# Row loads moved to ScalarE's DMA queue, first weight loads held, two staging blocks fewer, new orders on every engine

## The edit

`OWN_STAGE` goes from 6 to 4, so that only the softmax ring serves as extra staging, and the waits that guarded the other two places go. Seven weight loads of layer 0 wait for a TensorE job each. Row loads 2 to 13 and `rin` are issued by ScalarE; all but one of the row loads write 112 partitions and not 128. All five orders are new, banks included; the cut below has all of SyncE's and the start of three others.

```diff
-OWN_STAGE = 6
+OWN_STAGE = 4
+START_AFTER = {("w", 0, "sa_k", 0): ("v", 0, 0, 0), ("w", 0, "sa_k", 1): ("v", 0, 0, 4), ("w", 0, "sa_q", 1): ("v", 0, 1, 4),
+               ("w", 0, "sa_v", 0): ("qk", 0, 0), ("w", 0, "ca_k", 0): ("qk", 0, 1), ("w", 0, "sa_v", 1): ("qk", 0, 3),
+               ("w", 0, "ca_k", 1): ("qk", 0, 5)}
 PE_WORDS = (
-    "v.0.0.2:0 v.0.0.4:1 v.0.1.4:2 v.0.0.0:3 v.0.1.5:4 turn.0.0:5 v.0.0.5:0 turn.0.1:1 v.0.0.1:6 v.0.0.3:5 qk.0.0:1 "
-    "qk.0.3:7 qk.0.1:3 qk.0.2:6 qk.0.5:1 qk.0.4:3 qk.0.7:5 qk.0.6:7 ss.0.0:2 ss.0.1:6 ss.0.2:4 sv.0.1.1:0 sv.0.0.1:1 "
+    "v.0.0.0:0 v.0.0.4:1 v.0.0.2:2 turn.0.0:0 v.0.1.4:3 v.0.1.5:2 turn.0.1:4 v.0.0.1:5 v.0.0.3:0 v.0.0.5:1 qk.0.0:2 "
+    "qk.0.1:0 qk.0.3:2 qk.0.2:0 qk.0.5:3 qk.0.7:0 ss.0.0:4 qk.0.4:2 qk.0.6:3 sv.0.0.0:1 ss.0.1:2 ss.0.2:6 ss.0.3:4 "
...
 DVE_WORDS = (
-    "ctx.0 wl.0.ca_v.0 ctx.1 stat.0.0 wl.0.ca_v.1 cen.0.0 stat.0.1 norm.0.0 cen.0.1 norm.0.1 wl.0.sa_q.0 turn.0.0 "
+    "ctx.0 wl.0.ca_v.0 ctx.1 stat.0.0 cen.0.0 wl.0.ca_v.1 v.0.0.0 norm.0.0 stat.0.1 v.0.0.2 cen.0.1 norm.0.1 "
...
 POOL_WORDS = (
-    "pow.0.0 pow.0.1 bias.0.0 wl.0.ca_k.0 wl.0.sa_v.1 wl.0.ca_k.1 bias.0.1 pow.1.0 pow.1.1 bias.1.0 wl.1.ca_v.1 "
+    "pow.0.0 bias.0.0 pow.0.1 bias.0.1 wl.0.sa_v.1 wl.0.ca_k.1 pow.1.0 pow.1.1 wl.0.ca_o.1 wl.1.ca_v.1 bias.1.0 "
...
 SP_WORDS = (
-    "ctx.0 w.0.ca_v.0 ctx.1 w.0.ca_v.1 x rows.0 w.0.sa_q.0 w.0.sa_k.0 w.0.ca_k.0 w.0.sa_k.1 w.0.sa_q.1 cols "
-    "w.0.sa_v.0 w.0.sa_v.1 w.0.ca_k.1 rows.1 rows.2 w.0.sa_o.0 w.0.sa_o.1 w.0.ca_q.0 w.0.ca_q.1 w.0.ca_o.0 "
-    "w.0.ca_o.1 w.1.ca_v.0 w.1.ca_v.1 w.0.ff_1.0 w.0.ff_1.1 w.0.ff_2.0 w.0.ff_2.1 w.1.sa_q.0 w.1.sa_q.1 w.1.ca_k.0 "
-    "rows.3 w.1.ca_k.1 w.1.sa_k.0 w.1.sa_k.1 rows.4 w.1.sa_v.0 w.1.sa_v.1 w.1.sa_o.0 rows.5 w.1.sa_o.1 w.1.ca_q.0 "
...
+    "ctx.0 w.0.ca_v.0 ctx.1 w.0.ca_v.1 x rows.0 rows.1 w.0.sa_q.0 w.0.sa_k.0 w.0.sa_k.1 w.0.sa_q.1 w.0.sa_v.0 "
+    "w.0.ca_k.0 w.0.sa_v.1 cols w.0.ca_k.1 w.0.sa_o.0 w.0.sa_o.1 w.0.ca_q.0 w.0.ca_q.1 w.0.ca_o.0 w.0.ca_o.1 "
+    "w.1.ca_v.0 w.1.ca_v.1 w.0.ff_1.0 w.0.ff_1.1 w.0.ff_2.0 w.0.ff_2.1 w.1.sa_q.0 w.1.sa_q.1 w.1.ca_k.0 w.1.ca_k.1 "
+    "w.1.sa_k.0 w.1.sa_k.1 w.1.sa_v.0 w.1.sa_v.1 w.1.sa_o.0 w.1.sa_o.1 w.1.ca_q.0 w.1.ca_q.1 w.1.ca_o.0 w.1.ca_o.1 "
...
-    stages = [P[:, :, :].rearrange("p r n -> p (r n)")[:, n * BLK:(n + 1) * BLK] for n in range(4)]
-    stages += [VC[:, 1, 2 * BLK:3 * BLK], kT[:, :, :].rearrange("p f t -> p (f t)")[:, HP * T2 - BLK:HP * T2]]
+    stages = [P[:, :, :].rearrange("p r n -> p (r n)")[:, n * BLK:(n + 1) * BLK] for n in range(OWN_STAGE)]
     stages += [stage[:, n, :] for n in range(STAGES)]
...
+    def load_rows(eng, e):
+
+        n = 128 if e == EVENTS - 1 else T
+        eng.dma_start(RW[0:n, e % 2, :, :].rearrange("p k d -> p (k d)"), rows_in[e:e + 1, :].broadcast_to([n, 3 * D])) \
+            .then_inc(rows_loaded[e % 2], 16)
...
                 elif kind == "w":
                     n = W_AT[job[1:]]
+                    if job in START_AFTER:
+                        ahead = START_AFTER[job]
+                        sp.wait_ge(ready[ahead[0]], PE_NTH[ahead])
                     if stage_use(n) > 1:
                         sp.wait_ge(w_split[stage_of(n)], stage_use(n) - 1)
                     sp.dma_start(stages[stage_of(n)], weights[n]).then_inc(stage_in[stage_of(n)], 16)
                 elif kind == "rows":
-                    e = job[1]
-                    if e >= 2:
-                        sp.wait_ge(ln_xn, max(DVE_NTH["norm", e - 2, b] for b in range(B)))
-                        sp.wait_ge(bias_added, max(POOL_NTH["bias", e - 2, b] for b in range(B)))
-                    sp.dma_start(RW[:, e % 2, :, :].rearrange("p k d -> p (k d)"),
-                                 rows_in[e:e + 1, :].broadcast_to([128, 3 * D])).then_inc(rows_loaded[e % 2], 16)
...
+                    load_rows(sp, job[1])
...
-                if kind == "ctx":
+                if kind == "rows":
+                    e = job[1]
+                    act.wait_ge(ln_xn, max(DVE_NTH["norm", e - 2, b] for b in range(B)))
+                    act.wait_ge(bias_added, max(POOL_NTH["bias", e - 2, b] for b in range(B)))
+                    load_rows(nc.scalar, e)
+                elif kind == "rin":
...
```

More of the change, by code:

```diff
@@ L487, in _ @@
                 elif kind == "rows":
-                    e = job[1]
-                    if e >= 2:
-                        sp.wait_ge(ln_xn, max(DVE_NTH["norm", e - 2, b] for b in range(B)))
-                        sp.wait_ge(bias_added, max(POOL_NTH["bias", e - 2, b] for b in range(B)))
-                    sp.dma_start(RW[:, e % 2, :, :].rearrange("p k d -> p (k d)"),
-                                 rows_in[e:e + 1, :].broadcast_to([128, 3 * D])).then_inc(rows_loaded[e % 2], 16)
-                elif kind == "rin":
-                    sp.wait_ge(ready["p"], PE_NTH["p", L - 1, 2 * HP - 1])
-                    sp.dma_start(RI.rearrange("p k d -> p (k d)"),
-                                 rows_in[EVENTS + 1:EVENTS + 2, 0:2 * D].broadcast_to([T, 2 * D])).then_inc(in_rows, 16)
+                    load_rows(sp, job[1])
                 elif kind == "store":
@@ L845, in exp_heads @@
                 if job[:2] == ("ss", 0):
-                    for n in range(4):
+                    for n in range(OWN_STAGE):
                         await_block(act, *WEIGHTS[n][1:])
@@ L857, in _ @@
                     o = ps[:, bank, :]
-                if kind == "ctx":
+                if kind == "rows":
[4 more added lines that the diff above has]
+                elif kind == "rin":
+                    act.wait_ge(ready["p"], PE_NTH["p", L - 1, 2 * HP - 1])
+                    nc.scalar.dma_start(RI.rearrange("p k d -> p (k d)"),
+                                        rows_in[EVENTS + 1:EVENTS + 2, 0:2 * D].broadcast_to([T, 2 * D])).then_inc(in_rows, 16)
+                elif kind == "ctx":
                     b = job[1]
@@ L877, in _ @@
                     act.wait_ge(ready[kind], PE_NTH[job])
-                    if l == 0 and hp >= 3:
-                        await_block(act, *WEIGHTS[5][1:])
                     nc.scalar.activation(qT[:, hp, :], o[:, 0:T2], ACT.Copy, scale=-SCALE)
@@ L937, in _ @@
                     act.wait_ge(ready[kind], PE_NTH[job])
-                    if (l, b) == (0, 1) and n >= 4:
-                        await_block(act, *WEIGHTS[4][1:])
                     copy(VC[0:KC, b, vc:vc + 512], o[0:KC, :]).then_inc(freeing(job), 1)
@@ L1050, in _ @@
                     dve.wait_ge(ready[kind], PE_NTH[job])
-                    if l == 0 and hp >= 3:
-                        await_block(dve, *WEIGHTS[5][1:])
                     nc.vector.tensor_scalar(qT[:, hp, :], o[:, 0:T2], -SCALE, None, ALU.mult)
@@ L1114, in _ @@
                     dve.wait_ge(ready[kind], PE_NTH[job])
-                    if (l, b) == (0, 1) and n >= 4:
-                        await_block(dve, *WEIGHTS[4][1:])
                     nc.vector.tensor_copy(VC[0:KC, b, vc:vc + 512], o[0:KC, :]).then_inc(freeing(job), 1)
```

## What the kernel has to compute

```python
for i in range(4):
    h = ln(x, ln1_g[i], ln1_b[i])
    q, k, v = split(h @ w_qkv[i])
    x = mha(heads(q), heads(k), heads(v)) @ w_sa_o[i] + b_sa_o[i] + x
    h = ln(x, ln2_g[i], ln2_b[i])
    q = h @ w_q[i]
    k, v = split(context @ w_kv[i])
    x = mha(heads(q), heads(k), heads(v)) @ w_ca_o[i] + b_ca_o[i] + x
    h = ln(x, ln3_g[i], ln3_b[i])
    x = gelu(h @ w_ff1[i] + b_ff1[i]) @ w_ff2[i] + b_ff2[i] + x
tok = context @ W_proj + b_proj
routed = softmax(einsum('bnd,bsd->bns', x, tok) / 16) @ tok
ps_n, in_n = ln(x, g_state, beta_state), ln(routed, g_input, beta_input)
u, r = sigmoid([ps_n, in_n] @ W_u + b_u), sigmoid([ps_n, in_n] @ W_r + b_r)
cand = tanh([r * ps_n, in_n] @ W_n + b_n)
return ln((1 - u) * x + u * cand, g_out, beta_out)
```

## Baseline

| what | value |
|---|---|
| median of 3 runs | 535.82 us (535.15 to 537.71) |
| profiled execution, its own time | 535.71 us |
| span of its slowest core (all cores) | 533.6 us (527.9 to 533.6) |
| busy: TensorE, VectorE, ScalarE, GpSimd | 95%, 73%, 64%, 30% of the span |
| weight load into a staging block | 3.8 us from issue to landing (median of 78) |
| rounding of a block on ScalarE | 1071 ns (mean of 78) |
| low part on VectorE, on GpSimd | 1238 ns a block; 785 ns for each of four pieces |
| row load | 384 KB, 5.1 us to landing (median of 14) |

### One profiled run, no edit

One profiled execution on the slowest core, in us unless ns is written; L12 is line 12 of the kernel. 1 busy time (PEld: TensorE's weight loads), 2 busy tenths in 40 slices (PEclk: granted clock), 3 DMA queues, 4 the chain that ended last, 5 costly groups with the idle time before them and its releaser, 6 DMA issues.

```text
span 533.6 us, 12545 instructions; the slowest of 8 cores (527.9 to 533.6 us)
## 1 busy us (share of the span) xinstructions
PE 504.5 (95%) x4260; PEld 436.6 (82%) x4260; DVE 388.8 (73%) x775; ACT 340.5 (64%) x893; POOL 158.3 (30%) x217
## 2 busy tenths in 40 slices
PE   1999999999899999999999999999999999999983
PEld 1888887879897877889988988788998878789963
DVE  3659879796557869986648777987648758876686
ACT  3679487864439657776537758875559648773431
POOL 0170130434014244242534413341344044003130
PEclk9999999999899999999999999999999999999998
DMA  8535443321433213321343132431341323200200
GB/s 225 196 109 148 135 144 120 110 80 41 149 109 119 75 50 115 120 80 41 111 148 120 54 118 56 152 119 41 94 155 61 120 79 109 72 2 1 88 1 18
DMA packets 15118, 51.83 MB, mean 97 GB/s; under 512 B 1808, under 2 KB 2032, under 8 KB 15056
## 3 DMA queue, kind: packets, MB, share of 16 engines
q1 hardware_dynamic: 15056, 51.03, 30.1%
HBM read 50.79 MB, written 0.23 MB: 96 GB/s over the span
## 4 chain that ended last, share of the span: by engine, by line
PE 81%; DVE 7%; issue 4%; DMA 3%; POOL 2%; ACT 1%; DVEq 0%; SPq 0%; POOLq 0%; ACTq 0%
PE ps L567 11%; PE ps L734 9%; PE ps L553 8%; PE ps L758 8%; PE ps L555 7%; PE ps L554 7%; PE ps L594 5%; PE ps L595 5%; PE ps L600 5%; PE ps L657 3%; DMA stage<-weights 2%; PE ps L574 2%; PE ps L582 2%; PE ps L581 2%; PE ps L573 2%
## 5 line engine op out<-in xcount | busy, mean ns | idle before, releaser
L529 POOL TENSOR_TENSOR w_low<-stage,w_high 128x256 fp32r<-128x256 f32 x152 | 114.2, 785 | 170.8 <-ACT w_high L840 166.8
L849 ACT ACTIVATE probs<-ps,minus_max 112x112 f32<-112x112 f32 (+1 forms) x258 | 116.2, 497 | 30.6 <-DVE minus_max L1067 27.4
L840 ACT ACTIVATE w_high<-stage 128x1024 fp32r<-128x1024 f32 x78 | 83.0, 1071 | 29.0 <-DMA stage<-weights 19.8
L516 POOL TENSOR_TENSOR rstd<-var_eps,minus_half 112x1 f32<-112x1 f32 x30 | 21.5, 716 | 178.3 <-DVE var_eps L985 178.3
L1067 DVE TENSOR_REDUCE minus_max<-ps 112x2 f32<-112x750 f32 x64 | 58.0, 931 | 11.7 <-PE ps L734 11.2
L567 PE MATMUL ps<-ident,probs 112*125 112x112 f32 (+1 forms) x518 | 63.7, 270 | 2.6 <-DVE probs L1085 1.3
L567 PEld LDWEIGHTS ps<-ident,probs 112*125 112x125 f32 (+1 forms) x518 | 59.7, 175 | 7.4 <-issue 5.4
L594 PE MATMUL ps<-hT_high,w_high 128*128 128x224 f32 x256 | 64.4, 277 | 0.7 <-issue 0.5
L595 PE MATMUL ps<-hT_high,w_low 128*128 128x224 f32 x256 | 63.8, 275 | 0.0
L849 ACT ACTIVATION_READ_ACCUMULATOR probs<-ps,minus_max 112x1 f32 x258 | 60.7, 238 | 0.0
L1001 DVE TENSOR_TENSOR w_low<-stage,w_high 128x1024 fp32r<-128x1024 f32 x40 | 49.4, 1238 | 15.1 <-ACT w_high L840 15.1
(11 more groups left out here) (134 smaller groups left out, 1077.0 us busy)
## 6 DMA issues: line engine op xcount, KB each, us to landing
stage<-weights SPq DMA_DIRECT2D x78, 512.0 KB, 3.8
event_rows<-rows SPq DMA_DIRECT2D x14, 384.0 KB, 5.1
probs<-weights SPq DMA_DIRECT2D x4, 512.0 KB, 9.5
values<-ctx_t SPq DMA_DIRECT2D x2, 376.0 KB, 5.5
values<-weights SPq DMA_DIRECT2D x1, 512.0 KB, 12.6
kT<-weights SPq DMA_DIRECT2D x1, 512.0 KB, 13.2
X<-x SPq DMA_DIRECT2D x1, 224.0 KB, 8.7
values<-rows SPq DMA_DIRECT2D x1, 224.0 KB, 4.2
```

Source lines behind the costliest of these rows:

```text
L529: last = nc.gpsimd.tensor_tensor(WL[:, slot_of(n), cc], stages[stage_of(n)][:, cc], WH[:, slot_of(n), cc].bitcast(F32), ALU.subtract)
L840: return nc.scalar.activation(o, i, ACT.Copy)
L849: last = nc.scalar.activation(p, s, ACT.Exp, bias=least, scale=scale, accum_out=total)
```

## Timing with the edit

Faster: a run takes 0.58% less time than it did.

The changed kernel took 533.32 us (median of 15 runs, 532.54 to 534.52) where the kernel before took 536.72 us beside it: a ratio of 0.9942, 95% interval 0.9927 to 0.9956, some 3.1 us less.

A forecast was written before the change was run, and what follows sets the result against it. The prediction took TensorE, busy 95% of the span, to bound the kernel. Its terms: 535.8 - 3 (stall) - 1.4 (orders) + 1 (held loads, lost stages) = 532.4 us, with a range of 526 to 539.

The forecast's parts named there:

- its largest term: Weight load behind a row load that waits for GpSimd's bias addition: moving row loads to ScalarE's queue saves about 3 us.
- orders: TensorE's short waits between 100 and 300 us, 4.3 us in all: a third, 1.4 us, counted as gained.
- head: Start, 10.8 us without a matmul, not shortened; layer 0's weights later through held loads and two lost stages, charged 1 us.
- tail: End of the kernel, 11.2 us idle: rests on a serial chain that the change does not shorten.
- stall: Weight load of 6.61 us behind a waiting row load; TensorE's 1.43 us idle plus about 1.7 us of clock, about 3 us gone.
- the main term: About 3 us saved once no weight load stands behind a bias addition in SyncE's in-order queue.
- The way to the other side: Held loads delay the first output projection's weights; TensorE waits some 4 us, loses clock: 540 us; slower by over 0.5%: 0.18.

## Looking back

### Why the prediction came out as it did

The forecast was 532.4 us, 3.4 us less; 3.1 us less were measured. The sum held, but its largest term was credited to the wrong thing, and it is in part luck that the sum held: the orders gave more than forecast, and head and tail took it back. The table has the mean of the eight cores of the profiled executions, whose sum is the 2.1 us that these lie apart. Norm e is again VectorE's last write of the rows of layer norm e, counted from 0; norm 2 opens layer 0's feed-forward, norm 3 layer 1's self-attention and norm 4 its cross-attention, and the last stage begins with TensorE's first matmul of the final score.

| term | stretch | forecast | traces |
|---|---|---|---|
| head | start to norm 2 | +1 us | +1.7 us |
| stall | norm 2 to norm 4 | -3 us | -2.7 us |
| orders | norm 4 to the last stage | -1.4 us | -2.6 us |
| tail | last stage | 0 | +1.5 us |

**The main cause.** TensorE no longer waits in layer 1 for evictions that stand in ScalarE's list behind the rounding of a late weight block. From norm 2 to norm 4 the cores take 59.6 us instead of 62.3 us, 2.7 us less, and TensorE is busy without a break, at full clock, between 140 and 150 us. To free the weight load was not enough. With the row loads issued by ScalarE and all else as before, the kernel took 537.0 us, a ratio of 0.9997: no gain. With the same move and two roundings placed later in ScalarE's list it took 534.1 us (0.9956), and the stretch 59.7 us. In the changed kernel ScalarE still waits 7.8 us for weight blocks between these norms on the slowest core, up to 3.3 us at once, but no wait of TensorE for an eviction follows from it. Under the new orders, which also put two of GpSimd's bias additions ahead of a low part, the stretch from norm 2 to norm 3 stayed short even with the row loads at SyncE's old places (18.8 us; 20.7 before). Whether the later roundings would do without the move was not tried.

**The stall, and the step that failed.** The prediction found the right stall: a row load that waits for GpSimd's bias addition stands ahead of a weight load, ScalarE waits for that load, and TensorE for the eviction behind it. In the kernel before:

```profile
139.74 1.06 ACT L840 ACTIVATE w_high<-stage 128x1024 fp32r<-128x1024 f32 x1 [3.39 <-DMA stage<-weights]
...
141.43 0.34 PE L553 MATMUL ps<-w_high,g_high 128*112 128x256 f32 x1 [1.93 <-ACT values L840]
```

The prediction's 1.43 us are the part of this wait that lies behind 140 us; the whole is 1.93 us, and some clock. The step that failed is "With the row loads on ScalarE's queue no weight load stands behind a bias addition, so about 3 us go". The first half came true, and the load went out earlier, as the stretch from norm 2 to norm 3 shows (20.7 to 18.2 us with the move alone). The second half did not follow, because the next limit was as near: with the move alone ScalarE then waited 6.29 us for a block two further on, which the ring of two staging blocks could not load sooner, with an eviction right behind it, and TensorE waited 2.14 us; the stretch from norm 3 to norm 4 grew from 41.6 to 43.7 us. The prediction had named ScalarE's in-order queue as the place where the load was waited for, but had not looked at the job that comes next in it.

The Trainium skill's page "TensorE: Matmul & The Clock Gate", in its paragraph on engine queue depths (section "Architectural detail: the array is 16× 32×32, not 1× 128×128"), says that ScalarE's queue is a strict first-in first-out one. The trace of the kernel with the move alone agrees: a bank that was ready for the last 2.9 of the 6.29 us was evicted only behind the rounding.

**The orders.** The prediction counted 1.4 us from short waits between 100 and 300 us, a third of 4.3 us. These 4.3 us still held 0.5 us of the stall; without it the idle time there went from 3.8 to 3.0 us on the slowest core. Over the eight cores TensorE's idle time from norm 4 to the last stage went from 3.0 to 1.9 us, so as idle time the term was of about the right size. The stretch itself fell by 2.6 us, from 315.3 to 312.7 us, and no run shows what the other 1.5 us are; with the row loads moved and the two roundings later, but the old orders otherwise, it took 316.1 us, so they come with the rest of the change. What the term left out is that the orders also hold the second half of the main term.

**The head.** The prediction charged 1 us for the held loads and the lost staging blocks. Norm 2 did come 1.7 us later, but the holds are not the reason: without them norm 0 stays at 18.6 us and norm 2 at 126.6 us (16.6 and 125.2 before the change, 18.9 and 126.9 with it). In the changed kernel's slowest core the first row load takes its place beside a second one and the two land 12.0 and 12.7 us after their issue, where the single one of before took 10.0 us; TensorE's first transpose now comes fourth in its list where it came sixth, and waits:

```profile
18.26 0.38 PE L570 MATMUL ps<-ident,x_normed 112*128 112x112 f32 x2 [1.92 <-DVE x_normed L1037]
```

Which share is the second row load's and which the new orders' was not separated, and neither the two lost staging blocks nor the row loads of 112 partitions were tried by themselves.

**The tail.** The prediction took it as unchanged. It gave back some of the gain: from TensorE's first score matmul of the last stage (mean of eight cores, 502.7 us before, 499.2 us after) to the end went 28.3 us and then 29.8 us. TensorE idled 1.0 us more there, and its granted clock had a mean of 0.88 instead of 0.91. The queue of the row loads is not the reason: with them on ScalarE under the old orders the tail stayed at 28.3 us, and with them back on SyncE, behind weight loads, under the new orders it took 30.0 us. No run isolates which job of the new orders does it.

**The way to the other side.** It was put at 540 us, by late weights of layer 0. That did not happen. The nearest thing to it came from another side: with the row loads at their old places in SyncE's list under the new orders, TensorE waited 8.9 us for one block in layer 1, and the kernel took 544.7 us. The new orders need the row loads out of the way; on SyncE's own list, but behind weight loads that can go, they do no harm in the cores' traces (59.6 us from norm 2 to norm 4), though only one comparable time, 532.5 us, was had for that.

The Trainium skill's page "DMA: Bandwidth & Descriptors" says, in the section "Issuing engines are not separate DMA queues", that transfers started by different engines run on the same 16 DMA engines, so that spreading them saves issuing time alone. These runs agree as far as bandwidth goes, since no gain by the second queue as such was seen. What the second queue can save beside the 0.3 us of an issue is a wait in the issuing engine's list: 87 us of SyncE's time here, of which some 2.5 us had reached TensorE between norm 2 and norm 3.

### What to carry to other kernels

A transfer that waits for a result blocks every transfer behind it in its engine's list, so place it behind the loads that can go, or on another engine; then look at once for the next job in the chain, for in an in-order list it may wait just as long. Put the job that waits for a load behind the evictions that TensorE is short of. A set of orders and the place of its waits belong together: under one set of orders the same row loads cost nothing that showed at one place and 11 us at another.

### What the runs showed of the hardware

- The clock's price of a wait: in the ten microseconds with 1.43 us of idle TensorE, in the kernel before, its granted clock had a mean of 0.83; with the 8.9 us wait, which the row loads at their old places under the new orders brought, it was 0.59 over the ten microseconds that hold the wait's second half and what followed, and back at 1.00 in the next ten. The two levels are 1.2 and 2.4 GHz, and these means mix them. From norm 3 to norm 4 that kernel's cores had 8.7 us of idle TensorE, and the length of the stretch times what its mean granted clock lacked to 1.00 was another 4.7 us (means of eight cores).
- In the head of the kernel before, the granted clock reads 1.00, but the first matmuls of 128 x 512 start some 0.43 us apart, up to 16.5 us, and later ones of the same shape 0.23 us apart. In the changed kernel the same matmuls are again some 0.43 us apart between 19.5 and 22.1 us, where the clock reads 0.77 (20 to 26 us). So the pace of the first matmuls fits the lower level, and the column does not show it.
- Issuing a row load took 0.32 us of ScalarE's list in the changed kernel and 0.33 us of SyncE's in the kernel before (medians).
